# Adding the down projection's bias by a bf16 matmul instead of by two extra rows of its weights

## The chip, the cores and the metric

One Trainium2 chip, of which the kernel uses one core. The metric is the device time of one execution in microseconds (us); the median of three runs is compared. The engines are TensorE (PE, with its weight loads shown apart as PEld), VectorE (DVE), ScalarE (ACT), GpSimd (POOL) and SyncE (SP), which issues the DMAs.

## What is computed

The reference works on x of shape (8, 512, 128) in float32. Two branches start from the same layer norm of x:

```
xn = layernorm(x)
# branch s: linear attention, then a gated feed-forward network, each with a residual and a layer norm
qkv = xn @ Wqkv + bqkv;  qp = elu(q) + 1;  kp = elu(k) + 1
attn = (qp @ (kp.T @ v)) / (qp @ sum(kp) + 1e-6)
x1 = layer_norm(xn + attn, g1, b1)
ffn = (silu(x1 @ Wg + bg) * (x1 @ Wu + bu)) @ Wd + bd        # hidden width 341
s = layer_norm(x1 + ffn, g2, b2)
# branch g: three cycles of a small network (128, 64, 32, 1) that scales a twisted copy of the state
g = silu(three_cycles(xn))
out = x + s * g
```

What matters here is the input of the last layer norm, x1 + ffn. The kernel keeps x1 as its normalised value times g1, without b1, so the sum that the down projection has to deliver is hidden @ Wd + (bd + b1).

## The kernel before

Tokens lie on the 128 partitions: a batch is four tiles of 128 tokens, 32 tiles in all. Each engine has its own program, written out by hand, and semaphores tie them together; nothing is reordered by a scheduler. Four stretches follow one another, and the times are those of the profiled execution.

From 0 to 12 us the constants and the first batch are loaded, and the biases of q, k and v are prepared. `split_bias` on DVE cuts each of three bias columns into three bf16 parts (`bias_split`), PE turns them (line 1138), and DVE copies them to three rows of `bias3`, whose other 125 rows are zero (line 817). A matmul of an all-ones bf16 tile (`ones_bf`) with `bias3` then adds a bias to PSUM: lines 964 and 977.

From 12 to 67 us the loop over the eight batches of PE runs the projections (lines 962 to 978), the sum of k times v (line 987), the numerator (line 998) and the transposes of xn and x1 (line 942). These use pairs of a high and a low part: the 512-column matmuls of lines 962, 963, 966, 975, 976 and 978 are in float32r, a form that passes the array once. From about 67 to 106 us the three cycles of branch g run, in which DVE updates `r_tok` (lines 658, 661, 672).

From 106 to 163 us PE does the feed-forward network. For each batch b there are three chunks of the hidden width (128, 128 and 85 rows). `gate_up` makes six float32r matmuls of 512 columns for each chunk (lines 1094 to 1096), ACT applies silu (line 459), DVE multiplies (line 713) into `hid`. After the second and the third chunk of batch b+1, `down(b, tiles)` does two token tiles of batch b: three float32 matmuls of 128x128 for each tile (line 1105), with a tile of `hid` as the weights and `wd` as the moving operand. A float32 matmul stands in the trace as two records, so six matmuls are "x12". DVE adds x1g (line 722), takes mean and variance, POOL computes the inverse root (lines 244, 245), ACT normalises (line 469), and DVE and POOL finish. The last batch has its own `down_last` (lines 1123, 1130) and its own finish in halves.

The bias bd + b1 comes in through the weights. `hid` has 87 rows in its last chunk instead of 85 (`DOWN_ROWS`), of which the last two are ones: POOL sets them once (line 339, with the semaphore `hid_ones`). The two matching rows of `wd` are bd and b1. DVE puts these two columns into the tile `mix` (line 778), PE turns it (`turn_rows`, line 1081), and DVE adds the outcome to the loaded `wd` (`add_rows`, line 786), on which the first `numerator` waits (`wd_ready`).

Of the kernel before, what the change touches and what calls it, by code (L numbers as in the profile page):

```python
# [24 lines left out]
BF16 = mybir.dt.bfloat16  # L25
ALU = mybir.AluOpType
ACT = mybir.ActivationFunctionType

P = 128
# [6 lines left out]
ACT_NORMS = 5  # L36
DOWN_ROWS = CHUNK_ROWS[:-1] + [CHUNK_ROWS[-1] + 2]
EARLY = 2
# [18 lines left out]
def gated_block(nc, x, w_first, w_small, w_ffn, w_down, cols, rows, out):  # L57
# [3 lines left out]
    with ExitStack() as ctx:  # L61
# [12 lines left out]
        row = sb("row", [P, 3 * D])  # L74
        bias3 = sb("bias3", [P, 384], BF16)
        bias_col = sb("bias_col", [P, 3])
        bias_split = sb("bias_split", [P, 3, 4], BF16)
        eye_bf = sb("eye_bf", [P, P], BF16)
# [26 lines left out]
        ffn_scaled = r_flat[:, 1344:1344 + 2 * HID]  # L105
        mix = r_flat[:, 2048:2048 + P]
        x1g = sb("x1g", [P, BATCHES, TILES, D])
# [15 lines left out]
        def in_pq(at, n):  # L123
# [30 lines left out]
        ps_h3 = bank[5][:, 0:SEQ // 2]  # L154
        ps_bias = bank[1][:, 0:3 * D // 2].bitcast(BF16)
        ps_wd = bank67[:, 2, 0:D]
        ps_gf = bank[2][:, 0:3 * BATCHES].rearrange("p (a b) -> p a b", a=3)
# [11 lines left out]
        down_loaded, cols_loaded, rows_loaded = sem("down_loaded"), sem("cols_loaded"), sem("rows_loaded")  # L169
        mix_zero, mix_ready, mix_ps, wd_ready, hid_ones = [  # L170
            sem(n) for n in ("mix_zero", "mix_ready", "mix_ps", "wd_ready", "hid_ones")]
        sign_ready, first_hi_ready, centred = sem("sign_ready"), sem("first_hi_ready"), sem("centred")
# [58 lines left out]
        def _(pool):  # L231
# [103 lines left out]
            for j in range(PAIRS):  # L335
                scalars_2(j)
            pool.wait_ge(r_ready, 2 * (PAIRS + 2))
            for i in range(2):
                pool.memset(hid[i][64:P, CHUNKS - 1], 1.0).then_inc(hid_ones, 1)
            pool.wait_ge(hid_ones, 2)  # L340
            for j in range(PAIRS):
# [188 lines left out]
        def _(dve):  # L530
# [172 lines left out]
            def hidden(n):  # L703

                b, c = divmod(n, CHUNKS)
                m = CHUNK_ROWS[c]
                dve.wait_ge(up_ps, n + 1)
                dve.wait_ge(sg_ready, n + 1)
                if b >= 2:
                    dve.wait_ge(down_ps, b - 1)  # L710
                elif c == CHUNKS - 1:
                    dve.wait_ge(hid_ones, b + 1)
                dve.scalar_tensor_tensor(out=hid[b % 2][0:m, c], in0=up_of(n)[0:m],  # L713
                                         scalar=bffn[0:m, CHUNKS + c:CHUNKS + c + 1], in1=sg[n % 2][0:m],
                                         op0=ALU.add, op1=ALU.mult).then_inc(hid_ready, 1)
# [57 lines left out]

            def bias_rows():

                dve.wait_ge(mix_zero, 1)
                for i, name in enumerate(("bd", "b1")):
                    last = dve.tensor_copy(mix[:, CHUNK_ROWS[-1] + i:CHUNK_ROWS[-1] + i + 1],
                                           col[:, COL[name]:COL[name] + 1])
                last.then_inc(mix_ready, 1)  # L780

            def add_rows():

                dve.wait_ge(mix_ps, 1)
                dve.wait_ge(down_loaded, 16)
                dve.tensor_tensor(wd[:, CHUNKS - 1], wd[:, CHUNKS - 1], ps_wd, ALU.add).then_inc(wd_ready, 1)

            def split_bias():

                dve.wait_ge(cols_loaded, 16)  # L790
                dve.tensor_scalar(bias_col[:, 0:2], col[:, 0:2], 1.0, None, ALU.add)
                link(dve.tensor_copy(bias_col[:, 2:3], col[:, 2:3]))
                for part in range(3):
                    last = dve.tensor_copy(bias_split[:, :, part], bias_col[:])
                    if part < 2:
                        link(last)
                        link(dve.tensor_tensor(bias_col[:], bias_col[:], bias_split[:, :, part], ALU.subtract))
                last.then_inc(split_ready, 1)
# [5 lines left out]
            dve.memset(v1[:, :, D:D + 1], 1.0)  # L804
            dve.memset(mix, 0.0).then_inc(mix_zero, 1)
            for i, s in enumerate((-1.0, 1.0, 1.0, -1.0)):
# [17 lines left out]
            lo_x(0)  # L824
            bias_rows()
            dve.tensor_scalar(half_b4[:], col[:, COL["cn_b4"]:COL["cn_b4"] + 1], 0.5, None, ALU.mult)
# [6 lines left out]
            for b in range(BATCHES):  # L833
                if b >= 2:
                    add_eps(b - 2)
                feature_q(b)
                if b >= 2:
                    invert_den(b - 2)
                feature_k(TILES * b)
                if b == BATCHES - 1:  # L840
                    dve.wait_ge(xT_lo_ready, BATCHES)
                    dve.tensor_tensor(ctx_sum[:], sum_hi[:], sum_lo[:], ALU.add).then_inc(ctx_ready, 1)
                if b >= 1:
                    copy_kv(b - 1)
                if b >= 2:
                    attend(b - 2)
                feature_k(TILES * b + 1)
                if b + 1 < BATCHES:
                    lo_x(b + 1)
                if b >= 2:  # L850
                    measure_u1(b - 2)
                feature_k(TILES * b + 2)
                if b >= 2:
                    moments(1, b - 2)
                feature_k(TILES * b + 3)
                if b >= 2:
                    negate_mean(1, b - 2)
                if b + 3 < BATCHES:
                    dve.wait_ge(x_loaded[b + 3], 16)
                    measure(0, b + 3, x_tok[:, b + 3])  # L860
                if 3 <= b < BATCHES - 1:
                    lo_x1(b - 3)
                if b + 3 < BATCHES:
                    moments(0, b + 3)
                    negate_mean(0, b + 3)

                if b == 0:
                    add_rows()
                if b == 1:
                    dve.wait_ge(ffn_loaded, 16)  # L870
                    dve.tensor_scalar(ffn_scaled[:], ffn_raw[:], col[:, COL["g1"]:COL["g1"] + 1], None,
                                      ALU.mult).then_inc(ffn_step, 1)
                if b == 5:
                    dve.wait_ge(ffn_step, 1)
                    dve.tensor_copy(ffn_hi[:], ffn_scaled[:]).then_inc(ffn_step, 1)
                if b == 6:
                    dve.wait_ge(ffn_step, 2)
                    dve.tensor_tensor(ffn_lo[:], ffn_scaled[:], ffn_hi[:].bitcast(F32),
                                      ALU.subtract).then_inc(ffn_ready, 1)
# [59 lines left out]
        def _(pe):  # L939
# [50 lines left out]
            def numerator(b):  # L990
                pe.wait_ge(kv_ready, b + 1)
                pe.wait_ge(qf_ready, b + 1)
                if b >= 1:
                    pe.wait_ge(u1_ready, b)
                else:
                    pe.wait_ge(wd_ready, 1)
                for t in range(TILES):
# [79 lines left out]

            def turn_rows():

                pe.wait_ge(mix_ready, 1)  # L1080
                pe.matmul(ps_wd, mix, eye, start=True, stop=True).then_inc(mix_ps, 1)

            def gate_up(n, parts=(0, 1)):
# [14 lines left out]
            def down(b, tiles):  # L1098
# [4 lines left out]
                for t in tiles:  # L1103
                    for c, m in enumerate(DOWN_ROWS):
                        last = pe.matmul(dst[:, t * P:(t + 1) * P], hid[b % 2][0:m, c, t * P:(t + 1) * P],  # L1105
                                         wd[0:m, c], start=(c == 0), stop=(c == CHUNKS - 1))
                if tiles[-1] == TILES - 1:
                    last.then_inc(down_ps, 1)

            def down_last():  # L1110

                b = BATCHES - 1
                for t in range(TILES):
# [4 lines left out]
                    if t == 2:  # L1118
                        pe.wait_ge(hid_ready, CHUNKS * (b + 1) - 1)
                    for c in range(CHUNKS - 1):  # L1120
                        pe.wait_ge(hid_ready, CHUNKS * b + c + 1)
                        m = DOWN_ROWS[c]
                        pe.matmul(ps_last[t][:, 0:D], hid[b % 2][0:m, c, t * P:(t + 1) * P], wd[0:m, c],
                                  start=(c == 0), stop=False)
                pe.wait_ge(hid_ready, CHUNKS * (b + 1))
                c = CHUNKS - 1
                m = DOWN_ROWS[c]
                for tiles in HALVES:
# [7 lines left out]
            pe.wait_ge(split_ready, 1)  # L1136
            for i in range(3):
                last = pe.transpose(ps_bias[0:3, i * D:(i + 1) * D], bias_split[:, i, 0:3], eye_bf[:])
            last.then_inc(bias_ps, 1)
            transpose_x(0)  # L1140
            for b in range(BATCHES):
                project_q(b)
                for t in range(TILES):
# [4 lines left out]
                    if t == 1 and b + 1 < BATCHES:  # L1148
                        transpose_x(b + 1)
                    if n == TILES - 1:  # L1150
                        turn_rows()
                    if t == 3 and b >= 1:
# [99 lines left out]
```

## Time and profile before

| | before |
|---|---|
| median of 3 runs | 175.03 us (174.35 to 175.16) |
| the profiled execution's own time | 174.35 us |
| its span in the trace | 172.4 us |
| PE busy | 154.7 us (90%) |
| DVE busy | 147.2 us (85%) |
| ACT busy | 122.6 us (71%) |
| POOL busy | 110.3 us (64%) |

The own time holds 2 us beyond the span of the trace. The shares are averages over stretches with different limits; which engine sets the pace has to be read stretch by stretch. PE records start when they start, but their ends are modelled, so for PE the distances between starts, or the pieces of the chain, tell more than the durations.

### The profile page before, as it was taken

The page shows a single profiled execution, that of the slowest core. Times are in us where ns is not written, and L with a number is a line of the kernel's source. Part 1 is how long each engine was busy: PE and PEld are TensorE (multiplying, and loading weights), DVE is VectorE, ACT ScalarE, POOL GpSimd, SP SyncE. Part 2 cuts the span into 40 slices and gives each one's busy share as a digit, 9 for nine tenths or more (in the row PEclk, how much of TensorE's full clock was granted, in tenths as well). Part 3 has the DMA queues.
Part 4 walks back from the last instruction along what each step waited for, and adds up shares of the span by engine and source line. Part 5 has one row for each costly group of instructions (what it writes and reads, how often), then busy time and mean ns, then how long its engine had stood idle before and what let it go on. Part 6 is the DMA issues. An engine that isn't in the chain of part 4 may idle for free.

```text
span 172.4 us, 3424 instructions
## 1 busy us (share of the span) xinstructions
PE 154.7 (90%) x951; PEld 113.2 (66%) x951; DVE 147.2 (85%) x578; ACT 122.6 (71%) x312; POOL 110.3 (64%) x206
## 2 busy tenths in 40 slices
PE   0389999999999999999999989999999999999900
PEld 0256777778777679555555554788888888888800
DVE  4994879899987899979999996978889999878874
ACT  2238856989898887988888876896687677563330
POOL 0269667969998449990011148369969679687980
PEclk9999999999999999999999999999999999999975
DMA  4891000000000000000000000000001011010013
GB/s 108 274 361 54 0 0 6 0 0 4 0 4 0 0 8 0 0 0 0 4 0 0 6 0 0 2 0 6 0 0 61 4 63 61 0 61 39 25 61 122
DMA packets 3330, 5.74 MB, mean 33 GB/s; under 512 B 496, under 2 KB 1136, under 8 KB 3312
## 3 DMA queue, kind: packets, MB, share of 16 engines
q1 hardware_dynamic: 3312, 5.52, 9.3%
q8 instruction: 8, 0.13, 0.3%
q14 instruction: 10, 0.08, 0.1%
HBM read 3.43 MB, written 2.10 MB: 32 GB/s over the span
## 4 chain that ended last, share of the span: by engine, by line
PE 53%; DVE 19%; POOL 15%; ACT 6%; issue 3%; DMA 1%; DVEq 0%; ACTq 0%; POOLq 0%
PE bank L1105 9%; PE bank L1094 6%; PE bank L1095 6%; PE bank L1096 6%; DVE r_tok L658 5%; DVE pq L672 5%; PE bank L942 5%; POOL rstd L245 5%; DVE r_tok L661 4%; PE bank L975 2%; PE bank L976 2%; PE bank L1028 2%; PE bank L978 2%; PE bank L987 2%; PE bank L998 2%
## 5 line engine op out<-in xcount | busy, mean ns | idle before, releaser
L459 ACT ACTIVATE pq<-bank,bffn 128x512 f32<-128x512 f32 (+1 forms) x24 | 16.4, 686 | 13.9 <-PE bank L1096 13.9
L245 POOL TENSOR_TENSOR rstd<-ve,minus_half 128x4 f32<-128x4 f32 (+1 forms) x25 | 24.7, 987 | 2.1
L1105 PEld LDWEIGHTS bank<-wd,pq 128*128 128x128 f32 x168 | 20.9, 191 | 1.5
L244 POOL TENSOR_SCALAR ve<-mv 128x4 f32<-128x4 f32 (+1 forms) x25 | 5.5, 221 | 25.3 <-DVE nm L558 24.3
L1105 PE MATMUL bank<-wd,pq 128*128 128x128 f32 x168 | 21.0, 274 | 0.0
L1094 PE MATMUL bank<-x_hi,ffn_hi 128*128 128x512 f32 (+1 forms) x48 | 20.4, 424 | 0.0
L713 DVE SCALAR_TENSOR_TENSOR pq<-bank,bffn,pq 128x512 f32<-128x512 f32 (+1 forms) x24 | 17.6, 744 | 3.0 <-PE bank L1096 2.0
L1095 PE MATMUL bank<-x_lo,ffn_hi 128*128 128x512 f32 (+1 forms) x48 | 19.0, 395 | 0.0
L1096 PE MATMUL bank<-x_hi,ffn_lo 128*128 128x512 f32 (+1 forms) x48 | 19.0, 395 | 0.0
L410 ACT ACTIVATE q_stage<-bank,col 128x512 f32<-128x512 f32 x24 | 16.3, 687 | 2.2 <-PE bank L942 1.1
L978 PE MATMUL bank<-first_hi,xT_lo 128*128 128x512 f32 x32 | 15.4, 483 | 0.0
L975 PE MATMUL bank<-first_hi,xT_hi 128*128 128x512 f32 x32 | 14.8, 463 | 0.0
L374 ACT ACTIVATE ek<-bank,minus_one 128x128 f32<-128x128 f32 x32 | 12.1, 378 | 3.1 <-PE bank L978 1.9
L296 POOL TENSOR_TENSOR ab<-cpl 128x8 f32<-128x8 f32 x4 | 1.3, 320 | 20.2 <-DVE cpl L644 20.2
L469 ACT ACTIVATE bank<-pq,nmr,rstd 128x128 f32<-128x128 f32 x24 | 9.6, 447 | 5.1 <-POOL nmr L256 5.1
L597 DVE SCALAR_TENSOR_TENSOR kf<-ek,bank 128x128 f32<-128x128 f32 x32 | 8.9, 278 | 4.9 <-ACT pq L378 4.7
L419 ACT ACTIVATE h<-bank,col 128x256 f32<-128x256 f32 x24 | 10.1, 471 | 4.2 <-PE bank L1028 4.2
L1028 PE MATMUL bank<-q_stage,small 128*64 128x512 f32 x48 | 12.9, 618 | 0.0
L378 ACT COPY pq<-bank 128x256 f32<-128x256 f32 x32 | 12.9, 403 | 0.0
L976 PE MATMUL bank<-first_lo,xT_hi 128*128 128x512 f32 x32 | 12.9, 403 | 0.0
L987 PEld LDWEIGHTS bank<-v,kf 128*128 128x128 f32 x64 | 11.7, 190 | 1.7 <-issue 0.2
L250 POOL TENSOR_SCALAR xn_tok<-x_tok,nm,rstd 128x128 f32<-128x128 f32 x28 | 12.3, 452 | 0.8
(137 smaller groups left out, 454.1 us busy)
## 6 DMA issues: line engine op xcount, KB each, us to landing
x_tok<-in_x SPq DMA_DIRECT2D x8, 256.0 KB, 7.3
out<-pq SPq DMA_DIRECT2D x7, 256.0 KB, 2.0
r_tok<-in_w_ffn SPq DMA_DIRECT2D x1, 341.0 KB, 7.1
r_tok<-in_w_first SPq DMA_DIRECT2D x1, 320.0 KB, 3.8
out<-pq SPq DMA_DIRECT2D x2, 128.0 KB, 1.8
small<-in_w_small SPq DMA_DIRECT2D x1, 242.0 KB, 3.4
row<-in_rows SPq DMA_DIRECT2D x1, 192.0 KB, 6.7
wd<-in_w_down SPq DMA_DIRECT2D x1, 192.0 KB, 7.1
```

Source lines behind the costliest of these rows:

```text
L245: return pool.tensor_tensor(rstd[i][:, b, ts], ve[i][:, b, ts], minus_half[:, ts], ALU.pow)
L410: act.activation(h1[:, s % 2, par], ps_h1[par][:], ACT.Gelu, scale=-1.0 if s >= 2 * PAIRS else 1.0, bias=col[:, COL["cn_b1"]:COL["cn_b1"] ...
L459: act.activation(sg[n % 2][0:m], gate_of(n)[0:m], ACT.Silu, bias=bffn[0:m, c:c + 1]).then_inc(sg_ready, 1)
L713: dve.scalar_tensor_tensor(out=hid[b % 2][0:m, c], in0=up_of(n)[0:m], scalar=bffn[0:m, CHUNKS + c:CHUNKS + c + 1], in1=sg[n % 2][0:m], op0 ...
L975: pe.matmul(dst[:], hi, first_hi[:, 0:4 * D], start=True, stop=False)
L976: pe.matmul(dst[:], hi, first_lo[:, 0:4 * D], start=False, stop=False)
L978: pe.matmul(dst[:], lo, first_hi[:, 0:4 * D], start=False, stop=True).then_inc(k_ps, 1)
L1028: last = pe.matmul(ps_h2[s % 2][64 * par:64 * par + 64, :], sm("cn_w2"), h1[:, s % 2, par], start=True, stop=True)
L1094: pe.matmul(dst[0:m], ffn_hi[:, w], x1_hi[:, b], start=True, stop=False)
L1095: pe.matmul(dst[0:m], ffn_hi[:, w], x1_lo[:, b], start=False, stop=False)
L1096: pe.matmul(dst[0:m], ffn_lo[:, w], x1_hi[:, b], start=False, stop=True).then_inc(done, 1)
L1105: last = pe.matmul(dst[:, t * P:(t + 1) * P], hid[b % 2][0:m, c, t * P:(t + 1) * P], wd[0:m, c], start=(c == 0), stop=(c == CHUNKS - 1))
```

## The change

The bias no longer passes through `hid` and `wd`. A fourth column, bd + b1, joins the three of `split_bias` (one more DVE instruction; the others work on 4 columns instead of 3), is cut in three bf16 parts, turned by a fourth small transpose and copied with the others, so `bias3` has 128 more columns. Each token tile of the down projection then begins with one bf16 matmul, `ones_bf` times these 128 columns, in which `start` is set, and the three float32 matmuls add to it. That is 4 more matmuls for each batch, 28 in `down` and 4 in `down_last`. What leaves: the memset and the two column copies for `mix`, `turn_rows`, `add_rows`, the two memsets of POOL and the waits `mix_zero`, `mix_ready`, `mix_ps`, `wd_ready` and `hid_ones`.

```diff
-DOWN_ROWS = CHUNK_ROWS[:-1] + [CHUNK_ROWS[-1] + 2]
...
-        bias3 = sb("bias3", [P, 384], BF16)
-        bias_col = sb("bias_col", [P, 3])
-        bias_split = sb("bias_split", [P, 3, 4], BF16)
+        bias3 = sb("bias3", [P, 384 + D], BF16)
+        bias_col = sb("bias_col", [P, 4])
+        bias_split = sb("bias_split", [P, 4, 4], BF16)
...
-            pool.wait_ge(r_ready, 2 * (PAIRS + 2))
-            for i in range(2):
-                pool.memset(hid[i][64:P, CHUNKS - 1], 1.0).then_inc(hid_ones, 1)
-            pool.wait_ge(hid_ones, 2)
...
-                elif c == CHUNKS - 1:
-                    dve.wait_ge(hid_ones, b + 1)
...
-            def bias_rows():
-
-                dve.wait_ge(mix_zero, 1)
-                for i, name in enumerate(("bd", "b1")):
-                    last = dve.tensor_copy(mix[:, CHUNK_ROWS[-1] + i:CHUNK_ROWS[-1] + i + 1],
-                                           col[:, COL[name]:COL[name] + 1])
-                last.then_inc(mix_ready, 1)
-
-            def add_rows():
-
-                dve.wait_ge(mix_ps, 1)
-                dve.wait_ge(down_loaded, 16)
-                dve.tensor_tensor(wd[:, CHUNKS - 1], wd[:, CHUNKS - 1], ps_wd, ALU.add).then_inc(wd_ready, 1)
-
...
-                link(dve.tensor_copy(bias_col[:, 2:3], col[:, 2:3]))
+                dve.tensor_copy(bias_col[:, 2:3], col[:, 2:3])
+                link(dve.tensor_tensor(bias_col[:, 3:4], col[:, 3:4], col[:, COL["b1"]:COL["b1"] + 1], ALU.add))
...
-            dve.memset(mix, 0.0).then_inc(mix_zero, 1)
...
-            def turn_rows():
-
-                pe.wait_ge(mix_ready, 1)
-                pe.matmul(ps_wd, mix, eye, start=True, stop=True).then_inc(mix_ps, 1)
...
                 for t in tiles:
-                    for c, m in enumerate(DOWN_ROWS):
+                    pe.matmul(dst[:, t * P:(t + 1) * P], ones_bf[:, 0:P], bias3[:, 3 * D:4 * D], start=True, stop=False)
+                    for c, m in enumerate(CHUNK_ROWS):
                         last = pe.matmul(dst[:, t * P:(t + 1) * P], hid[b % 2][0:m, c, t * P:(t + 1) * P],
-                                         wd[0:m, c], start=(c == 0), stop=(c == CHUNKS - 1))
+                                         wd[0:m, c], start=False, stop=(c == CHUNKS - 1))
...
+                    pe.matmul(ps_last[t][:, 0:D], ones_bf[:, 0:P], bias3[:, 3 * D:4 * D], start=True, stop=False)
                     for c in range(CHUNKS - 1):
                         pe.wait_ge(hid_ready, CHUNKS * b + c + 1)
-                        m = DOWN_ROWS[c]
+                        m = CHUNK_ROWS[c]
...
-            for i in range(3):
+            for i in range(4):
                 last = pe.transpose(ps_bias[0:3, i * D:(i + 1) * D], bias_split[:, i, 0:3], eye_bf[:])
...
-                    if n == TILES - 1:
-                        turn_rows()
```

PE's program in the feed-forward network, from the last `gate_up` of a second chunk to the first of the next chunk. In the program of before, `down` for two tiles is six float32 matmuls in a row (line 1105; `pq` is the memory that `hid` lies in, and an x6 counts matmuls, not records):

```order
L1096 MATMUL bank<-x_hi,ffn_lo 128x512
L1105 MATMUL bank<-wd,pq 128x128 x6
L1094 MATMUL bank<-x_hi,ffn_hi 85x512
L1095 MATMUL bank<-x_lo,ffn_hi 85x512
L1096 MATMUL bank<-x_hi,ffn_lo 85x512
```

The same place in the changed program, whose line numbers are lower (1059 to 1061 for 1094 to 1096, 1071 for 1105; 1069 is the added matmul, with `bias` for `bias3`):

```order
L1061 MATMUL bank<-x_hi,ffn_lo 128x512
L1069 MATMUL bank<-bias,ones_bf 128x128
L1071 MATMUL bank<-wd,pq 128x128 x3
L1069 MATMUL bank<-bias,ones_bf 128x128
L1071 MATMUL bank<-wd,pq 128x128 x3
L1059 MATMUL bank<-x_hi,ffn_hi 85x512
```

A short bf16 matmul now stands ahead of every three float32 matmuls.

DVE's program at the head, from the first mean to the normalisation of the first batch, before:

```order
L791 TENSOR_SCALAR bias_col<-col 128x2
L792 COPY bias_col<-col 128x1
L794 CAST bias_split<-bias_col 128x3
L797 TENSOR_TENSOR bias_col<-bias_col,bias_split 128x3
...
L813 TENSOR_SCALAR r_tok<-r_tok,sign 128x128
L573 TENSOR_SCALAR xn_tok<-x_tok,nm,rstd 128x128 x4
L817 COPY bias<-bank 3x384
```

The same place in the changed program (766 to 773 for 791 to 797, 788 for 813, 564 for 573, 792 for 817):

```order
L766 TENSOR_SCALAR bias_col<-col 128x2
L767 COPY bias_col<-col 128x1
L768 TENSOR_TENSOR bias_col<-col 128x1
L770 CAST bias_split<-bias_col 128x4
L773 TENSOR_TENSOR bias_col<-bias_col,bias_split 128x4
...
L788 TENSOR_SCALAR r_tok<-r_tok,sign 128x128
L564 TENSOR_SCALAR xn_tok<-x_tok,nm,rstd 128x128 x4
L792 COPY bias<-bank 3x512
```

One instruction more stands ahead of the casts, and the copy out of PSUM has 128 more columns.

## Rows read from the trace of the kernel before

**Rows 1.** Stretches: start:end, length, then busy us (count) of each engine.

```profile
75.10:101.50 26.40, 25.94 (x164) 13.78 (x160) 26.12 (x101) 22.58 (x50) 5.61 (x19) 1.00 0.01 2
...
129.16:136.04 6.88, 6.88 (x45) 5.89 (x44) 6.45 (x20) 5.25 (x14) 5.20 (x7) 1.00 0.10 38
136.04:142.92 6.88, 6.88 (x45) 5.89 (x44) 6.45 (x20) 5.25 (x14) 5.21 (x7) 1.00 0.12 42
```

**Rows 2.** Chain of waits, 115 to 137 us: start, length, link.

```profile
115.40 1.34 PE bank L1105 x12
...
129.16 1.34 PE bank L1105 x12
130.50 0.24 PE bank L1094
...
131.89 1.34 PE bank L1105 x12
...
135.81 0.23 PE bank L1096
```

**Rows 3.** Chain of waits, one token tile of the projections.

```profile
15.45 0.24 PE bank L976
15.68 0.12 PE bank L977
15.81 0.23 PE bank L978
...
16.26 0.22 PE bank L1081 x2
```

**Rows 4.** Timeline of the same tile, matmul and weight loads: start, us, instruction, idle before.

```profile
15.29 0.40 PE L976 MATMUL bank<-first_lo,xT_hi 128*128 128x512 f32 x1
...
15.52 0.10 PEld L977 LDWEIGHTS bank<-bias,ones_bf 128*128 128x128 bf16 x1 [0.28 <-issue]
15.53 0.20 PEld L978 LDWEIGHTS bank<-first_hi,xT_lo 128*128 128x128 f32 x1
15.65 0.42 PEld L987 LDWEIGHTS bank<-v,kf 128*128 128x128 f32 x2
```

**Rows 5.** Timeline at 104 and 149 us, then line 1105 alone (ns min/median/max).

```profile
104.36 0.52 PEld L1052 LDWEIGHTS bank<-small,h 128*128 128x128 f32 x4 [0.81 <-issue]
...
149.64 1.50 PE L1105 MATMUL bank<-wd,pq 128*128 128x128 f32 x12
...
L1105 PE MATMUL bank<-wd,pq x168: 270/275/275, 115.2 to 160.5; 128*128 128x128 f32 x112, 87*128 87x128 f32 x56
```

**Rows 6.** Timeline of the first 19 us, what the change lengthens or takes out.

```profile
5.81 0.17 DVE L794 CAST bias_split<-bias_col 128x3 bf16<-128x3 f32 x1
5.95 0.29 DVE L813 TENSOR_SCALAR r_tok<-r_tok,sign 128x128 f32<-128x128 f32 x1
...
6.36 1.11 DVE L573 TENSOR_SCALAR xn_tok<-x_tok,nm,rstd 128x128 f32<-128x128 f32 x4
7.39 0.34 DVE L817 COPY bias<-bank 3x384 bf16<-3x384 bf16 x1
...
8.44 0.80 DVE L821 TENSOR_TENSOR first_lo<-r_tok,first_hi 128x640 fp32r<-128x640 f32 x1
...
9.42 0.80 PE L962 MATMUL bank<-xT_hi,first_hi 128*128 128x512 f32 x1 [0.78 <-ACT xT_hi L361]
...
18.50 0.29 DVE L786 TENSOR_TENSOR wd<-wd,bank 128x128 f32<-128x128 f32 x1
```

**Rows 7.** Timeline around 101 us: POOL's memsets and what follows on POOL.

```profile
101.39 0.99 POOL L339 MEMSET pq<- 64x512 f32 x2
...
103.47 0.20 POOL L305 TENSOR_TENSOR ab<-cpl,ab 128x8 f32<-128x8 f32 x1 [1.09 <-DVE cpl L644]
```

**Rows 8.** Chain of waits, 153 us to the end.

```profile
155.96 0.18 DVE nm L558
156.14 0.08 issue
156.21 0.20 POOL ve L244
...
164.27 0.20 POOL ve L244
...
166.05 0.46 ACT bank L469
```

**Rows 9.** Timeline of the same stretch: means of the last two batches, POOL behind them.

```profile
162.83 0.17 DVE L558 TENSOR_SCALAR nm<-mv 128x4 f32<-128x4 f32 x1
162.92 1.27 POOL L264 TENSOR_TENSOR pq<-pq,x_tok 128x512 f32<-128x512 f32 x1
...
164.86 0.15 DVE L558 TENSOR_SCALAR nm<-mv 128x2 f32<-128x2 f32 x1
...
166.10 0.19 POOL L244 TENSOR_SCALAR ve<-mv 128x2 f32<-128x2 f32 x1
```

More of the change, by code:

```diff
@@ L105, in gated_block @@
         ffn_scaled = r_flat[:, 1344:1344 + 2 * HID]
-        mix = r_flat[:, 2048:2048 + P]
         x1g = sb("x1g", [P, BATCHES, TILES, D])
@@ L154, in gated_block @@
         ps_h3 = bank[5][:, 0:SEQ // 2]
-        ps_bias = bank[1][:, 0:3 * D // 2].bitcast(BF16)
-        ps_wd = bank67[:, 2, 0:D]
+        ps_bias = bank[1][:, 0:SEQ // 2].bitcast(BF16)
         ps_gf = bank[2][:, 0:3 * BATCHES].rearrange("p (a b) -> p a b", a=3)
@@ L169, in gated_block @@
         down_loaded, cols_loaded, rows_loaded = sem("down_loaded"), sem("cols_loaded"), sem("rows_loaded")
-        mix_zero, mix_ready, mix_ps, wd_ready, hid_ones = [
-            sem(n) for n in ("mix_zero", "mix_ready", "mix_ps", "wd_ready", "hid_ones")]
         sign_ready, first_hi_ready, centred = sem("sign_ready"), sem("first_hi_ready"), sem("centred")
@@ L824, in _ @@
             lo_x(0)
-            bias_rows()
             dve.tensor_scalar(half_b4[:], col[:, COL["cn_b4"]:COL["cn_b4"] + 1], 0.5, None, ALU.mult)
@@ L865, in _ @@
                     negate_mean(0, b + 3)
-                if b == 0:
-                    add_rows()
                 if b == 1:
@@ L994, in numerator @@
                     pe.wait_ge(u1_ready, b)
-                else:
-                    pe.wait_ge(wd_ready, 1)
                 for t in range(TILES):
@@ L1119, in down_last @@
                         pe.wait_ge(hid_ready, CHUNKS * (b + 1) - 1)
+                    pe.matmul(ps_last[t][:, 0:D], ones_bf[:, 0:P], bias3[:, 3 * D:4 * D], start=True, stop=False)
                     for c in range(CHUNKS - 1):
                         pe.wait_ge(hid_ready, CHUNKS * b + c + 1)
-                        m = DOWN_ROWS[c]
+                        m = CHUNK_ROWS[c]
                         pe.matmul(ps_last[t][:, 0:D], hid[b % 2][0:m, c, t * P:(t + 1) * P], wd[0:m, c],
-                                  start=(c == 0), stop=False)
+                                  start=False, stop=False)
                 pe.wait_ge(hid_ready, CHUNKS * (b + 1))
                 c = CHUNKS - 1
-                m = DOWN_ROWS[c]
+                m = CHUNK_ROWS[c]
                 for tiles in HALVES:
```

## The prediction

> **What bounds the kernel now.** I read the page's shares first, then the busy times by stretch, then the chain of waits, and last the timeline of single instructions where a term of the sum had to be priced. PE is busy for 90% of the span, but that is an average. The stretches say more. In the three cycles, from 75 to 101 us, DVE is busy for 26.12 of 26.40 us and sets the pace. From 115 us on PE sets it: a batch of the feed-forward network takes 6.88 us, in which PE is busy for all 6.88, DVE for 6.45, ACT for 5.25 and POOL for 5.20 us [rows 1].
>
> The chain of waits confirms this, and gives the batch's make-up: from the `down` at 129.16 us to the same place at 136.04 us every piece belongs to PE, 18 float32r matmuls of 0.23 to 0.24 us and two groups of line 1105 of 1.34 us each [rows 2]. 18 x 0.233 + 2 x 1.34 is 6.87 us, which leaves no gap. So whatever is added to PE in this stretch is added to the batch, with nothing to hide it, up to the place where the chain leaves PE.
>
> It leaves PE close to the end. The `down` of batch 5 ends at about 153.9 us, DVE forms the mean of that batch by 156.1 us, and from 156.21 us POOL works through its queue until it takes up batch 6 at 164.27 us; ACT, DVE and the store follow [rows 8]. The `down` calls of batches 0 to 5 are ahead of that exit, those of batches 6 and 7 behind it. The last two only matter if they use up the slack of POOL's queue: the mean of batch 6 is there at 162.83 + 0.17 = 163.00 us and POOL begins with it at 164.27 us, 1.27 us later; the mean of the first half of batch 7 is there at 165.01 us and POOL takes it at 166.10 us, 1.09 us later [rows 9].
>
> **The change, part by part.**
>
> *The added matmuls.* There are 4 for each batch: 24 ahead of the chain's exit from PE, 8 behind it. Each is a bf16 matmul of 128 columns whose weights are the 128x128 `ones_bf`, and it stands ahead of a float32 matmul whose weights are a tile of `hid`. No row has exactly this, and the question is what one such matmul takes from PE.
>
> The nearest row is line 977: a bf16 matmul too, 128x128 weights, between other matmuls of four-byte weights, but with 256 columns. It takes 0.12 us of the chain, 32 times alike once the first batch has started [rows 3]. One could halve that for half the columns and say 0.06 us. The weight loads speak against it. Line 976 starts at 15.29 us and takes 0.24 us of the chain, so it gives up the array at 15.53 us [rows 3, 4]. The load of line 977 starts at 15.52 us, after 0.28 us of idling: it wasn't fetched ahead, as the float32 loads are. The load behind it, for line 978, starts at 15.53 us, and the next one, which can start only when line 978 is really under way, at 15.65 us [rows 4]. So 0.12 us pass from the start of a four-byte load to the start of its matmul, and the bf16 matmul lies within them. That interval is set by the load behind the bf16 matmul just as much as by its 256 columns.
>
> How long such a load takes the array is seen apart in line 1052, a float32 matmul with 128 weight columns in which only 4 columns move: 4 loads within 0.52 us, each of 0.19 us, thus (0.52 - 0.19) / 3 = 0.11 us from one to the next. In line 1105, with 128 columns moving, 12 records take 1.50 us, one of them 0.275 us: (1.50 - 0.275) / 11 = 0.111 us [rows 5]. The step is the same whether 4 or 128 columns move, so a load does not become shorter because the matmul over it is short. Behind the added matmul stands the float32 load of the first `hid` tile, which needs its 0.11 us; before, that load lay under the last record of the tile before, or under a 512-column matmul. Hence I take 0.12 us for each added matmul, the price of line 977. The lower end is 0.06 us, half of line 977, for the case that the load is partly done earlier. The upper end is 0.17 us: no overlap at all, 0.06 us of columns and 0.11 us of a float32 load.
>
> Here the Trainium skill gives another result. Its page "TensorE: Matmul & The Clock Gate", section "Back-to-back issue gap", puts a warm bf16 matmul of 128 columns at about 56 ns alone and at about 81 ns in a stream of pairs of load and matmul, which for 24 would make an estimate of 1.3 or 1.9 us. Its section "LDWEIGHTS (loading the stationary operand)" puts the load of 128 columns at 107 ns whatever the rows; by that rule, with which the trace's step of 0.111 us agrees, the load behind the short matmul would set the price.
>
> On the chain this makes 24 x 0.12 = 2.9 us, between 24 x 0.06 = 1.4 and 24 x 0.17 = 4.1 us. The batch should grow from 6.88 to 6.88 + 4 x 0.12 = 7.36 us. The 8 matmuls behind the exit delay batch 6 by 4 x 0.12 = 0.48 us against POOL's queue, which has 1.27 us, and batch 7 by 8 x 0.12 = 0.96 us, which has 1.09 us. Both are just covered; at 0.17 us batch 7 would be 1.36 us late, so another 0.3 us would show.
>
> *87 rows become 85.* In line 1105 the records with 87 and with 128 rows are alike: over all 168 of them the shortest has 270 and the longest 275 ns [rows 5]. Nothing is gained.
>
> *`turn_rows`.* Its two records of line 1081 take 0.22 us of the chain at 16.3 us, in a stretch where PE alone makes up the chain [rows 3]. From 31 us on ACT and then POOL carry it, so the gain lasts only if they were waiting for PE, and their lead is small. I take 0.2 us off.
>
> *`add_rows`, `bias_rows`, the memset of `mix`.* Line 786 is 0.29 us of DVE at 18.5 us [rows 6]; DVE isn't on the chain there, so I take 0 and keep 0.3 us more of gain as a bound. The memset and the two copies lie beside loads and other waits: 0. The wait for `wd_ready` holds nobody up, as line 786 is done by 18.79 us, about 3 us ahead of the first numerator.
>
> *The longer `split_bias`, transpose and copy.* One more DVE instruction of the 0.17 us kind begins within the stretch that ends with line 813 at 6.24 us; line 573 starts at 6.36 us, when POOL's root is there. The slack is 0.12 us, and the instruction adds about 0.1 us, as the others there overlap. The copy of line 817, 0.34 us for 384 columns, grows by a third of its columns, about 0.1 us at the most, and pushes line 821, which ends at 9.24 us; line 962 starts at 9.42 us and waits for ACT [rows 6]. Both are covered; without the cover they would cost 0.1 us each. I take 0, with 0.2 us as a bound. The fourth transpose runs while DVE is in line 573.
>
> *POOL's memsets.* They run from 101.39 us, and POOL then idles for 1.09 us until DVE's coupling is there [rows 7]. The cover is POOL's own wait, so their end gives nothing. The wait for `hid_ones` is as long over before `hidden` comes to it.
>
> Sum: +2.9 - 0.2 = +2.7 us. On the profiled execution's own time, 174.35 us, that is 177.05 us. Its runs have the median 175.03 us, 0.68 us more, and on that the forecast is 177.7 us, 1.5% slower.
>
> **The rivals.**
>
> *Half price.* The load of the first `hid` tile is fetched further ahead than the rows of line 977 suggest, and an added matmul costs only its 128 columns, 0.06 us. For it: PE's float32 loads in general do start early. Against it: the load of line 978 starts only with the bf16 matmul. Time: 24 x 0.06 - 0.2 = +1.2, thus 176.3 us.
>
> *No overlap.* bf16 load, matmul and float32 load follow one another, 0.17 us each, and batch 7 overtakes POOL's queue: 4.1 + 0.3 - 0.2 = +4.2 us, thus 179.2 us. For it: the load of line 977 is already not fetched ahead. Against it: the chain's even 0.12 us.
>
> *Not slower.* The added matmul falls into the time that PE spends at the seam between float32r and float32 anyway, for example while a `hid` tile's load is under way, and costs nothing; what is left is the end of `turn_rows`: 175.03 - 0.2 = 174.8 us, and 174.5 us if `add_rows` was holding PE up. Its place is the start of every `down` tile, and it decides below 0.2 / 24 = 0.008 us for an added matmul. For it: the modelled ends of PE can hide idle time. Against it: the batch's pieces add up to 6.87 of 6.88 us, so there is no such time [rows 2].
>
> **How the numbers follow.** Forecast (0.10 to 0.14 us for each added matmul) 0.72; half price 0.15; no overlap 0.07; not slower 0.06. The range takes in the half price with its early gain, 176.3 - 0.3 = 176.0 us, and reaches up to the case without overlap, 179.2 us. A measurement of this kernel can tell about 0.5%, 0.9 us, from no change. Slower by more than that are the first three cases, less 0.01 for a half price that lies lower still: 0.93. Within it is most of the last case and that 0.01: 0.06. Faster by more would need the early gain to be over 0.9 us with the bias for nothing: 0.01.
>
> **What would show it.** In the chain of the changed kernel the distance between the same `down` of two batches should be 7.36 us; 7.12 us speaks for half price, 7.56 us for no overlap, 6.88 us for not slower. The bf16 load of the added matmul should start only with its matmul, and the float32 load right behind it. The start of the feed-forward network, the first `down` at 115.40 us before [rows 2], should come about 0.2 us sooner; if it comes later, the head was not covered. At the end POOL should still carry the chain, with 0.1 us left to batch 7. The prediction is wrong if PE is no longer what a batch waits for, or if the first 115 us move by more than 0.5 us.

## The result and the profile after

| | before | after |
|---|---|---|
| median | 175.0 us (4 runs) | 177.33 us (176.55 to 178.18, 4 runs) |
| ratio | | 1.0153, 95% interval 1.0118 to 1.0188 |
| the profiled execution's own time | 174.35 us | 177.86 us |
| span | 172.4 us | 175.9 us |
| PE busy | 154.7 us | 159.1 us |

The changed kernel is 2.3 us slower; 2.7 us were forecast. A second measurement of both, in other runs, gave the same ratio, 1.0153 (1.0112 to 1.0195), with the medians 177.88 and 175.38 us.

First the stretches of the changed kernel, one batch of the feed-forward network each. The columns are start:end, length, and the busy time and count of PE, PE's loads, DVE, ACT and POOL. They answer to [rows 1].

```profile
123.58:130.94 7.36, 7.36 (x48) 5.97 (x48) 5.42 (x18) 5.25 (x14) 5.17 (x7) 1.00 0.00 1
130.94:138.30 7.36, 7.36 (x48) 5.97 (x48) 6.47 (x20) 5.25 (x14) 5.18 (x7) 1.00 0.09 36
```

The batch takes 7.36 us instead of 6.88 us. PE fills it as it did before. DVE, ACT and POOL have the same work in a longer batch and wait more (DVE has 6.47 us of work in the second row, 6.45 us in [rows 1]; the first row cuts its work at another place and catches two instructions fewer). This is what a stretch looks like in which one engine sets the pace: each addition to it comes out one to one.

The chain of waits of the changed kernel shows where the 0.48 us lie; these rows answer to [rows 2]. Line 1069 is the added matmul, 1071 the float32 matmuls of `down`.

```profile
116.22 0.07 PE bank L1069
116.29 0.72 PE bank L1071 x6
117.01 0.06 PE bank L1069
117.07 0.72 PE bank L1071 x6
117.79 0.23 PE bank L1059
...
123.58 0.07 PE bank L1069
...
130.94 0.07 PE bank L1069
```

Two tiles of `down` took 1.34 us and take 117.79 - 116.22 = 1.57 us now. Only half of the 0.23 us stands under the added matmul's own name, 0.07 and 0.06 us. The other half is in the float32 matmuls behind it: six records take 0.72 us instead of 0.67 us. Whoever looks only at the new line would put the price at half of what it is.

Why the others grow is seen in the timeline of the changed kernel around a `down` (start, duration, instruction, idle time before it).

```profile
155.58 0.40 PE L1061 MATMUL bank<-x_hi,ffn_lo 128*85 128x512 f32 x1
155.82 0.10 PEld L1069 LDWEIGHTS bank<-bias,ones_bf 128*128 128x128 bf16 x1 [0.31 <-issue]
155.82 0.23 PE L1069 MATMUL bank<-bias,ones_bf 128*128 128x128 bf16 x1
155.82 0.76 PEld L1071 LDWEIGHTS bank<-wd,pq 128*128 128x128 f32 x6
...
156.50 0.10 PEld L1069 LDWEIGHTS bank<-bias,ones_bf 128*128 128x128 bf16 x1
156.61 0.22 PE L1069 MATMUL bank<-bias,ones_bf 128*128 128x128 bf16 x1
156.61 0.75 PEld L1071 LDWEIGHTS bank<-wd,pq 128*128 128x128 f32 x6
```

In both tiles the first float32 load starts with the added matmul, at 155.82 and at 156.61 us, and not earlier. The 0.11 us of this load outlast the added matmul, whose own piece in the chain is 0.07 or 0.06 us. The rest comes out in the first float32 matmul, which takes 0.17 us of the chain where a float32 record otherwise takes 0.11 us. The end of the same two tiles in the chain, cut off at 157 us:

```profile
156.78 0.06 PE bank L1069
156.84 0.17 PE bank L1071
```

So the price in the second tile is 0.06 + 0.17 - 0.11 = 0.12 us. In the first tile, the bf16 load too begins only when the 512-column matmul before it gives up the array (0.31 us of idling). In the second one, behind a float32 matmul, it starts 0.11 us ahead of its matmul, at 156.50 us.

The span grew by 3.5 us, more than these 24 x 0.12 = 2.9 us. The first `down` begins at 116.22 us instead of 115.40 us [rows 2], 0.82 us later, and that came about in the first 16 us: the first 512-column matmul of the third token tile (line 947, 975 before) stands in the chain at 15.48 us instead of 14.15 us, 1.33 us later, of which 0.5 us are made up again on the way. Two things differ there. The weights of the first projections landed later, so that DVE had to wait for them (the timeline, line 788, which is 813 in [rows 6]; before it had no wait there):

```profile
6.63 0.29 DVE L788 TENSOR_SCALAR r_tok<-r_tok,sign 128x128 f32<-128x128 f32 x1 [0.41 <-DMA r_tok<-in_w_first]
6.84 1.11 DVE L564 TENSOR_SCALAR xn_tok<-x_tok,nm,rstd 128x128 f32<-128x128 f32 x4
```

And the matmuls of 512 columns went at 0.43 us instead of 0.23 us for longer. The last experiment, the changed kernel again, takes this up.

### The profile page after: what moved, and what is told of

Its sections match the earlier page's. It is cut to its first block, busy times and chain, and to the rows that moved or that the text cites. A ratio compares the mean times of both kernels' runs of the same rounds, so it can differ in the third digit from the quotient of the medians.

```text
span 175.9 us, 3476 instructions
## 1 busy us (share of the span) xinstructions
PE 159.1 (90%) x982; PEld 114.5 (65%) x982; DVE 147.5 (84%) x575; ACT 122.4 (70%) x312; POOL 108.3 (62%) x204
## 4 chain that ended last, share of the span: by engine, by line
PE 58%; DVE 20%; POOL 9%; ACT 5%; issue 3%; DMA 3%; SPq 1%; DVEq 0%; ACTq 0%; POOLq 0%
PE bank L1071 12%; PE bank L1059 7%; PE bank L1061 6%; PE bank L1060 6%; DVE r_tok L649 5%; PE bank L914 5%; DVE pq L663 5%; DVE r_tok L652 4%; POOL rstd L240 3%; DMA r_tok<-in_w_first 3%; PE bank L950 2%; PE bank L947 2%; PE bank L948 2%; PE bank L998 2%; PE bank L959 2%
## 5 line engine op out<-in xcount | busy, mean ns | idle before, releaser
L1071 PE MATMUL bank<-wd,pq 128*128 128x128 f32 x168 | 23.4, 284 | 0.0
L950 PE MATMUL bank<-first_hi,xT_lo 128*128 128x512 f32 x32 | 15.9, 497 | 0.0
L947 PE MATMUL bank<-first_hi,xT_hi 128*128 128x512 f32 x32 | 15.1, 471 | 0.0
```

What stands on the lines that cost most here:

```text
L947: pe.matmul(dst[:], hi, first_hi[:, 0:4 * D], start=True, stop=False)
L950: pe.matmul(dst[:], lo, first_hi[:, 0:4 * D], start=False, stop=True).then_inc(k_ps, 1)
```

## The experiments

The times are medians, those of kernels of one group beside the kernel before on the same chip.

**Without the added matmuls.** In `down`, and likewise in `down_last`:

```diff
-                    pe.matmul(dst[:, t * P:(t + 1) * P], ones_bf[:, 0:P], bias3[:, 3 * D:4 * D], start=True, stop=False)
...
-                                         wd[0:m, c], start=False, stop=(c == CHUNKS - 1))
+                                         wd[0:m, c], start=(c == 0), stop=(c == CHUNKS - 1))
```

> The changed kernel without its added matmuls: in down and down_last the first float32 matmul starts the sum again, so the output lacks bd + b1; the longer head (fourth bias column) stays. Theory (the added matmuls are the whole loss, the head is covered): a batch of the feed-forward network is 6.88 us as before, and the time is that of the kernel before less 0.2 us for the matmul that turned the two columns, 174.8 us. Rival (the head costs something too, as the first down of the changed kernel came 0.82 us later in its trace): 175.6 us or more, with 6.88 us for the batch as well.

It took 174.8 us; the ratio to before is 1.000 (0.997 to 1.003). The chain of waits has the old `down` again, 6.88 us from batch to batch:

```profile
121.97 1.34 PE bank L1070 x12
...
128.85 1.34 PE bank L1070 x12
```

So the changed head costs nothing that can be measured, to within the 0.5 us of the interval, and the loss lies with the 32 added matmuls. The rival, 175.6 us or more, lies just outside the interval and falls. The first `down` comes at 115.09 us here, with the same head as in the changed kernel, 0.31 us ahead of the kernel before: the 0.82 us of delay there are no fixed cost of the head.

**The old kernel plus the same matmuls.** The other way round, with `zero_bf` as a tile of zeros:

```diff
+                    pe.matmul(dst[:, t * P:(t + 1) * P], ones_bf[:, 0:P], zero_bf[:], start=True, stop=False)
                     for c, m in enumerate(DOWN_ROWS):
...
-                                         wd[0:m, c], start=(c == 0), stop=(c == CHUNKS - 1))
+                                         wd[0:m, c], start=False, stop=(c == CHUNKS - 1))
```

> The kernel before with its rows of bd and b1 in the weights, and besides them the 32 bf16 matmuls of the changed kernel, here with a tile of zeros as the moving operand; all of its own head and its turned columns stay. Theory (the added matmuls are the whole loss): batch 7.36 us, time 175.0 + 24 x 0.12 = 177.9 us, 0.2 us above the changed kernel's sum because the turned columns stay. Rival (a part of the loss is the changed head): less than that, 177.3 us or lower.

It took 177.94 us, ratio 1.0166 (1.0111 to 1.0222), as expected, beside 177.88 us for the changed kernel in the same group. The difference of 0.06 us cannot tell the two theories apart, which lie 0.6 us from each other, with an interval of 1 us to either side; that the head is not to blame rests on the run without the added matmuls. What this run adds is that the same matmul has the same price in the old kernel, a batch of 7.37 us (122.88 to 130.25 us):

```profile
122.88 0.07 PE bank L1106
122.95 0.72 PE bank L1108 x6
...
130.25 0.07 PE bank L1106
```

**Half the columns.** In `down`, and likewise in `down_last`; the first float32 matmul starts the sum again, which is left out here:

```diff
-                    pe.matmul(dst[:, t * P:(t + 1) * P], ones_bf[:, 0:P], bias3[:, 3 * D:4 * D], start=True, stop=False)
+                    pe.matmul(dst[:, t * P:t * P + 64], ones_bf[:, 0:P], bias3[:, 3 * D:3 * D + 64], start=True, stop=True)
...
```

> The added bf16 matmul moves 64 columns instead of 128, and the first float32 matmul starts the sum anew, so the output lacks bd + b1. Theory (the price of 0.12 us is the float32 weight load that can only begin with the bf16 matmul, 0.11 us, plus the bf16 load): nothing changes, the batch stays at 7.36 us, the time at 177.3 us. Rival (the price goes by the columns moved): half the columns, half the price, 7.12 us for the batch, and 24 x 0.06 = 1.4 us less, 175.9 us.

The batch stayed at 7.36 us, from 115.39 to 122.75 us in the chain:

```profile
115.39 0.04 PE bank L1069
115.43 0.75 PE bank L1071 x6
116.18 0.03 PE bank L1069
...
122.75 0.04 PE bank L1069
```

The matmul's own share shrank from 0.07 and 0.06 to 0.04 and 0.03 us, and the float32 matmuls behind it took over what it gave up: 0.75 us instead of 0.72 us. So the price is not set by the columns. The median, 178.07 us, is 0.7 us above the expected 177.3 us, a difference within the scatter of 1.8 us that the four runs of this kernel show (177.06 to 178.84 us).

**Twice in a row.** In `down`, and likewise in `down_last`:

```diff
+                    pe.matmul(dst[:, t * P:(t + 1) * P], ones_bf[:, 0:P], bias3[:, 3 * D:4 * D], start=True, stop=True)
                     pe.matmul(dst[:, t * P:(t + 1) * P], ones_bf[:, 0:P], bias3[:, 3 * D:4 * D], start=True, stop=False)
```

> Every added matmul stands there twice in a row, the second starting the sum anew. Theory: the first of the two has no float32 load behind it, so it costs only its own bf16 load and 128 columns, 0.07 us; the second keeps its 0.12 us. Batch 7.36 + 4 x 0.07 = 7.64 us, time 177.3 + 28 x 0.07 = 179.2 us. Rival (each bf16 matmul has a fixed price of 0.12 us): batch 7.84 us, time 180.5 us.

The median was 179.29 us, the batch 7.58 us, from 123.76 to 131.34 us:

```profile
123.76 0.07 PE bank L1069
123.83 0.06 PE bank L1070
123.89 0.72 PE bank L1072 x6
...
131.34 0.07 PE bank L1069
```

A bf16 matmul with no float32 load behind it costs (7.58 - 7.36) / 4 = 0.055 us. I had put it at 0.07 us, with its load on top; the load of a second bf16 matmul does hide under the first. A fixed price of 0.12 us falls. The two prices belong together: 0.055 us where another bf16 matmul follows, 0.12 us where a float32 load follows. This leans on the trace: the second load starts at 123.61 us, with the first matmul (123.60 us), and the second matmul at 123.67 us.

The time came out as expected, 179.3 for 179.2 us, but not by the expected sum, and so in part by luck. Ahead of the chain's exit the trace has 24 x 0.055 = 1.3 us: DVE begins the residual of batch 5 at 158.90 us instead of 157.59 us. The span is 1.5 us longer than that of the changed kernel, so another 0.2 us come from the end, where the 8 matmuls are no longer fully covered and the chain of waits goes through PE to the last of `down_last`. The medians lie 2.0 us apart; the 0.5 us that are left are within the scatter of the changed kernel.

**One matmul for two tiles.**

```diff
+                pe.matmul(dst[:, tiles[0] * P:(tiles[-1] + 1) * P], ones_bf[:, 0:P],
+                          bias3[:, 3 * D:4 * D].unsqueeze(1).to_broadcast([P, len(tiles), D]), start=True, stop=False)
                 for t in tiles:
-                    pe.matmul(dst[:, t * P:(t + 1) * P], ones_bf[:, 0:P], bias3[:, 3 * D:4 * D], start=True, stop=False)
...
```

> One bf16 matmul of 256 columns adds the bias to both token tiles of a down call, the 128 columns of the bias being read twice; down_last is as in the changed kernel. Theory: 256 columns take as long as the float32 load behind them, as in line 977 of the kernel before, so one matmul costs 0.12 us and covers two tiles: batch 6.88 + 2 x 0.12 = 7.12 us, time 177.3 - 12 x 0.12 = 175.9 us. Rival (the price goes by the columns moved): 2 x 0.24 us, batch 7.36 us, time 177.3 us.

```profile
123.58 0.13 PE bank L1068
123.70 1.34 PE bank L1072 x12
...
130.70 0.12 PE bank L1068
```

Twice the columns cost 0.12 to 0.13 us, as one matmul of 128 does, and the batch takes 7.12 us (123.58 to 130.70 us). The six matmuls behind it are back at 1.34 us, since 256 columns cover the load. The median was 176.84 us, ratio 1.0092 (1.0057 to 1.0127). By the medians the kernel is better than the changed one, but not by the full 1.4 us: 0.9 us are missing. Trace against trace they are found: the span is 1.1 us shorter (174.8 instead of 175.9 us) although the first `down` begins 0.22 us later (116.44 instead of 116.22 us), which makes 1.3 us. Its head is slow (512 columns at 0.43 us until 14.5 us, see below). Whether the same holds for its other three runs is not shown.

**Without the last eight.** The added matmul stands under `if b < BATCHES - 2`, and `down_last` has none:

```diff
-                    pe.matmul(dst[:, t * P:(t + 1) * P], ones_bf[:, 0:P], bias3[:, 3 * D:4 * D], start=True, stop=False)
+                    if b < BATCHES - 2:
+                        pe.matmul(dst[:, t * P:(t + 1) * P], ones_bf[:, 0:P], bias3[:, 3 * D:4 * D], start=True, stop=False)
...
```

Where it is missing, the first float32 matmul starts the sum.

> The changed kernel without the added matmuls in the last two batches, whose output lacks bd + b1; batches 0 to 5 are as in the changed kernel. Theory (the 8 matmuls behind the exit of the chain are covered by the queue of POOL): the time stays within 0.1 us of the changed kernel, 177.3 us, and POOL takes up the mean of batch 6 as late as before in the stretch. Rival (the chain of the changed kernel ends by way of the last down, so these 8 count in full): 8 x 0.12 = 1.0 us less, 176.4 us.

It took 177.82 us against 177.88 us for the changed kernel beside it. Nothing of the rival's 1.0 us is seen, so these 8 are covered, with an uncertainty of about 0.6 us, an estimate from the scatter of the four and six runs; the traces say it more sharply. Here the chain and the timeline of the changed kernel have to be read together. Its chain of waits ends through PE and DVE and names the last `down`:

```profile
164.19 0.74 PE bank L1071 x6
...
164.96 0.70 DVE pq L711
...
167.06 0.76 issue
167.82 0.49 DVE pq L723 x2
...
171.29 0.67 DVE bank L735
```

One would take from it that the last matmuls count. But the timeline of the same kernel has two arrivals at line 735, 0.08 us apart: ACT is through at 169.60 + 1.61 = 171.21 us, DVE at 170.13 + 1.16 = 171.29 us.

```profile
167.00 0.91 DVE L549 TENSOR_SCALAR nm<-mv 128x4 f32<-128x4 f32 x1
...
168.00 0.19 POOL L239 TENSOR_SCALAR ve<-mv 128x4 f32<-128x4 f32 x1
...
169.60 1.61 ACT L460 ACTIVATE bank<-pq,nmr,rstd 128x128 f32<-128x128 f32 x4 [4.70 <-POOL nmr L251]
...
170.13 1.16 DVE L747 SCALAR_TENSOR_TENSOR pq<-pq,nm,tx_tok 128x128 f32<-128x128 f32 x4
...
171.25 0.70 DVE L735 TENSOR_TENSOR bank<-bank,tx_tok 128x512 f32<-128x512 f32 x1
```

In the kernel without the last eight the timeline has DVE ready 1.2 us earlier, yet line 735 starts at the same time, because it waits for ACT:

```profile
168.91 1.14 DVE L747 SCALAR_TENSOR_TENSOR pq<-pq,nm,tx_tok 128x128 f32<-128x128 f32 x4
171.27 0.70 DVE L735 TENSOR_TENSOR bank<-bank,tx_tok 128x512 f32<-128x512 f32 x1 [1.21 <-ACT bank L460]
```

Its chain of waits goes through POOL, which takes up batch 6 at 167.84 us, and ACT. Of the 1.2 us, 0.6 us are the mean of batch 6, which DVE begins at 166.41 us instead of 167.00 us; the rest is the long line 549 of the changed kernel, 0.91 us, which takes 0.17 us here (see the end). So the slack is used up to the last tenth in the changed kernel, and about half of that by this one instruction, not by the matmuls. With two chains that long side by side, the one that is printed may be the later by 0.08 us only.

**The bias rows packed by the host.** A version that could beat both: the kernel before, with bd and b1 as two rows of the down weights that are sent, so that `mix`, `bias_rows`, `turn_rows`, `add_rows` and their waits go:

```diff
-    w_down = padded(t["Wd"], CHUNKS * P).reshape(CHUNKS, P, D).transpose(1, 0, 2)
+    w_down = padded(np.concatenate([t["Wd"], t["bd"][None], t["b1"][None]]), CHUNKS * P).reshape(CHUNKS, P, D).transpose(1, 0, 2)
...
-                    if n == TILES - 1:
-                        turn_rows()
```

> The kernel before, but the two rows of bd and b1 lie in the down weights as the host packs them, so the tile mix, its memset and copies, the turning matmul, add_rows and the wait of the first numerator go; the rows of ones and their memsets stay. Theory: no matmul is added, one float32 matmul of 0.22 us goes from PE in the stretch that PE sets: 174.8 us, 0.1% under the kernel before. Rival (add_rows of 0.29 us on DVE held the loop back as well): 174.5 us. A second rival: 175.0 us, if ACT and POOL set the pace from 31 us on and absorb the lead.

It took 174.86 us against 175.38 us, ratio 0.9977 (0.9947 to 1.0007). The medians lie 0.5 us apart, which is nearer to the first rival than to the 0.2 us of the theory; the interval includes no change, so none of the three expectations is excluded. It has the lowest median of this group of four, but that it is faster than the kernel before is not shown. It is simpler than both.

**The changed kernel again.**

> The changed kernel once more, beside the other three on the same chip. Theory: batch 7.36 us whatever the start; 177.3 us, between 176.5 and 178.3 us, and the part of this scatter lies ahead of 20 us, in how long the first matmuls go at 0.43 us for 512 columns instead of 0.23 us. Rival: the scatter lies in the feed-forward stretch, and the batch comes out other than 7.36 us.

The batch was 7.36 us again, and the median 177.88 us (176.94 to 178.43, the slowest run 0.1 us above what was expected). The scatter seen in the traces lies at the head, as a comparison of two chains of waits shows. First the kernel without the added matmuls, then the changed kernel of this run; 947, 948 and 950 are the 512-column matmuls of the token projections.

```profile
12.05 0.43 PE bank L948
...
12.61 0.24 PE bank L950
12.85 0.23 PE bank L947
...
14.11 0.24 PE bank L947
```

```profile
13.60 0.43 PE bank L947
14.02 0.43 PE bank L948
...
14.69 0.43 PE bank L950
15.12 0.47 PE bank L914 x4
15.59 0.23 PE bank L947
```

The two programs are the same up to this point. In the one execution the slow matmuls end at 12.6 us, in the other at 15.1 us. The first matmul of the third token tile (line 947) stands at 14.11 us in the one and at 15.59 us in the other, 1.48 us later. The first 512-column matmul had started at 9.52 and at 9.97 us, which is 0.45 us of it; the other 1.0 us is the longer slow stretch.

The slow matmuls are a matter of the clock. 512 columns in 0.43 us are 1.2 GHz, the lower of its two levels. The trace's record of the granted clock begins, with the full 2.4 GHz, at 12.37 us in the one execution and at 15.06 us in the other, where the pace changes. Ahead of that there is no record, and the column of the granted clock, which prints 1.00 there as well, must not be read as full speed. PE had been running 512-column matmuls without a gap for 2.9 us in the one and for 5.1 us in the other when the clock rose.

The kernel before has a scatter of this size too: all but one of its 17 runs of that group lie between 173.93 and 176.07 us. So a comparison of two single executions can be 1 us off either way, and the batch distance of a trace says more about this change than its span.

## Why the prediction was right, and where it missed

- **PE sets the pace of the feed-forward network.** Right: 7.36 us for the batch, all of it PE.
- **0.12 us for each added matmul, set by the float32 load behind it.** Right in size, and the mechanism was tested from both sides: 64, 128 and 256 columns cost the same, and a bf16 matmul with no such load behind it costs 0.055 us. Half price (7.12 us) and no overlap (7.56 us) fall. One rival is left untested: a price of about 0.11 us for going from bf16 to float32 as such. Every float32 or float32r load behind a bf16 matmul had 128 weight columns here, so no run tells it from the load's own length.
- **The bf16 load starts only with its matmul.** Right for the tile behind a 512-column matmul, wrong for the one behind a float32 matmul, where it starts 0.11 us ahead. It changes nothing, as the load behind sets the price.
- **24 count and 8 are covered.** Right, by a margin of 0.08 us in one trace: leaving out the 8 gained nothing. Of the 0.1 us that batch 7 was to keep, about nothing was left; POOL takes up batch 6 at 168.00 us, 3.73 us after the 164.27 us of [rows 8], which is 0.82 us of the head and 2.9 us of the 24. That POOL would still carry the chain as it is printed was wrong by 0.08 us.
- **The row it was priced by.** Line 977 was said to take 0.12 us 32 times alike; the first of the 32, at the slow clock, takes 0.24 us. That changes nothing.
- **The head is covered.** Right within 0.5 us by the kernel without the added matmuls, 174.8 us against 175.0 us. The copy of 512 columns takes 0.40 us, 0.06 us more than before. But I had taken DVE's line 813 as always waiting for DVE; in some executions it waits for its DMA. The wait is not bound to the change: of seven traces with the changed head three have this wait (0.18 to 0.46 us), of three with the old head one (0.17 us). The late rise of the clock, at 14.7 us or later, is in five of the seven and in none of the three (12.6 to 13.2 us). Ten single executions do not settle whether the head has a part in that; the run without the added matmuls bounds it.
- **The first `down` 0.2 us sooner.** It came 0.82 us later in the profiled execution. By the prediction's own sign, first 115 us that move by more than 0.5 us, this spoke against it. Two kernels with the same head have it at 115.09 us (no added matmuls) and at 115.39 us (half the columns), so such a move needs no cost of the head. The step that failed is the comparison of one execution with another without asking how far the head scatters. The gain of 0.2 us for `turn_rows` is neither shown nor refuted.
- **The sum.** +2.7 us forecast, +2.3 and +2.5 us measured. The term of the added matmuls, 6 x 0.48 = 2.9 us, is shown by the batch; how much of the 0.2 to 0.4 us that is missing is a larger gain at the head and how much scatter stays open.

The page "TensorE: Matmul & The Clock Gate" of the Trainium skill, section "Back-to-back issue gap", puts a matmul of 128 columns alone at about 56 ns, and the doubled matmul agrees with its 0.055 us. The same section's 81 ns for a stream of load and matmul pairs is met by neither measurement, 0.055 us in front of a bf16 load and 0.12 us in front of a float32 load. Its section "LDWEIGHTS (loading the stationary operand)" puts a load of 128 columns at 107 ns, with which the 0.111 us of the float32 loads agree.

## What to carry to other kernels

Where PE sets the pace, price an added matmul by the longer of its own columns and the weight load of the matmul behind it (0.055 us in front of a bf16 load, 0.12 us in front of a float32 load here), and look for that price in the lines behind it, too. A constant that can ride along as extra contraction rows in a matmul that is there anyway costs nothing on PE (87 and 128 rows both took 270 to 275 ns [rows 5]), while a bias matmul of its own costs a slot each time; if it must be one, make it wide enough to cover the load that follows it. Count how many of the additions lie ahead of the place where the chain leaves the engine.

## What had not been expected

- DVE's line 549, which negates four means, took 0.91 us instead of 0.17 us where it fell into an operation of POOL over 512 columns (line 259, from 166.61 to 167.88 us); it ended at 167.91 us. In the kernel before the same line began just as one such operation ended, at 162.83 us [rows 9]. The stretching is not new with the change: in the kernel before, the same line took 0.99 us at 68.00 us, inside an operation of POOL over 512 columns (line 281, from 67.68 us). Why it waits and its neighbours do not wasn't tried.
- The 512-column matmuls at the head keep their slow pace until 12.4 to 15.3 us, by the start of the clock's record in the ten traces, differently in each execution, which alone moves the time by about 1 us.
